# Attention in blocks of four heads with two beats, maxima in three rotating banks

### What is the reference?

```python
def _mha(x, w_in, b_in, w_out, b_out):
    B, S, E = x.shape
    H = NUM_HEADS
    hd = E // H
    qkv = x @ w_in.T + b_in
    q, k, v = jnp.split(qkv, 3, axis=-1)
    split = lambda t: t.reshape(B, S, H, hd).transpose(0, 2, 1, 3)
    q, k, v = (split(q), split(k), split(v))
    scores = jnp.einsum('bhqd,bhkd->bhqk', q, k) / jnp.sqrt(jnp.asarray(hd, x.dtype))
    attn = jax.nn.softmax(scores, axis=-1)
    out = jnp.einsum('bhqk,bhkd->bhqd', attn, v)
    out = out.transpose(0, 2, 1, 3).reshape(B, S, E)
    return out @ w_out.T + b_out
```

### What does the change do?

A step of one pair becomes a block of all four heads of a quad, with two beats. In each beat TensorE makes the scores of one pair and the maximum scores of the other pair of a block further on, the two on different rows of the array, and then half of the columns (or half of the pieces) of the context of the block before, in all four groups. The context starts when both pairs are exponentiated. Maxima run six blocks (twelve beats) ahead. Three banks in turn take maximum scores, turned maxima and averages; one bank takes context sums. Before the maxima are turned the queries are made again in the same bank, so that ScalarE copies all 128 rows in one instruction, in place of one small copy for each group. While nothing but maxima runs ahead of the first block, two filler matmuls go into each beat (one beat of some of these slots has a late pick of queries or keys in their place).

```diff
 RINGS = 4
-LAG = 3
 AHEAD = 6
 SOFTMAX_SCALE = float(HD) ** -0.5
 FILLERS = 14
+EARLY_FILLERS = 2
+BODY_FILLERS = 0
+SCORES, PEAKS, CONTEXT = 0, 4, 7
+PEAK_BANKS = 3
...
+class Ring:
+
+
+    def __init__(self, eng, ready, found):
+        self.eng, self.ready, self.found, self.uses = eng, ready, found, []
+
+    def take(self, signal, count):
+
+        n = len(self.uses)
+        if n < PEAK_BANKS:
+            self.eng.wait_ge(self.ready.sem, self.ready.at(self.found))
+        else:
+            before, number = self.uses[n - PEAK_BANKS]
+            self.eng.wait_ge(before.sem, before.at(number))
+        self.uses.append((signal, count))
+        return PEAKS + n % PEAK_BANKS
...
+                def peak_scores(b, pair):
+                    level, some = blocks[b].level, blocks[b].pieces
+                    if pair == 0:
 
                         for of in range(2):
-                            stacked(pe, max((p for p in picks if p.bundle is level.bundle and p.of == of and p.half <= g.quads[-1] // 2), key=lambda p: p.number))
-                    for half in range(2):
-
-                        pe.wait_ge(sig("peak_found").sem, sig("peak_found").at(2 * number - 1 + half))
-                        rows = slice(step.group(half) * ROWS, (step.group(half) + 1) * ROWS)
-                        for i, (quad, t) in enumerate(step.blocks):
-                            last = pe.matmul(ps[0:level.tile, PEAKS + half, i * level.seq:(i + 1) * level.seq], level.queries[rows, quad, level.at(t)],
+                            stacked(pe, max((p for p in picks if p.bundle is level.bundle and p.of == of and p.half <= some[-1][0] // 2), key=lambda p: p.number))
+                    for i, (quad, t) in enumerate(some):
+                        for half in range(2):
+                            group = 2 * pair + half
+                            number = 4 * b + group
+                            if i == 0:
+                                peak_bank[number] = ring.take(sig("peak_found"), number + 1)
+                            rows = slice(group * ROWS, (group + 1) * ROWS)
+                            last = pe.matmul(ps[0:level.tile, peak_bank[number], i * level.seq:(i + 1) * level.seq], level.queries[rows, quad, level.at(t)],
                                              level.keys[rows, quad, :], start=(i == 0), stop=True, skip_group_check=True)
-                        last.then_inc(sig("peak_scores").sem, 1)
-
-                def peaks_turned(g, slot):
+                            if i == len(some) - 1:
+                                last.then_inc(sig("peak_scores").sem, 1)
...
+                def queries_again(g):
+
+                    level = g.level
+                    bank = turn_banks[g.number] = ring.take(sig("peak_rows"), g.number + 1)
+                    for i, quad in enumerate(g.quads):
+                        to = ps[:, bank, i * level.seq:(i + 1) * level.seq]
+                        pe.matmul(to, k.picks[:, 0, quad, 0, :], level.bundle.high[:, 0, level.columns], start=(i == 0), stop=False, skip_group_check=True)
+                        pe.matmul(to, k.picks[:, 0, quad, 1, :], level.bundle.low[:, 0, level.columns], start=False, stop=False, skip_group_check=True)
...
+                    for i, (quad, t) in enumerate(blocks[b].pieces):
+                        for half in range(2):
+                            group = 2 * pair + half
+                            rows = slice(group * ROWS, (group + 1) * ROWS)
+                            last = pe.matmul(score_ps(b, pair, half)[:, i * level.seq:(i + 1) * level.seq], level.keys[rows, quad, level.at(t)],
                                              level.queries[rows, quad, :], start=(i == 0), stop=True, skip_group_check=True)
...
+                def context(b, part):
+                    level, own, pieces = blocks[b].level, blocks[b].sums, blocks[b].pieces
+                    if part == 0:
+                        if blocks[b] is own.first:
+
+                            pe.wait_ge(sig("bank_kept").sem, sig("bank_kept").at(own.number))
+                        pe.wait_ge(sig("probs").sem, sig("probs").at(2 * b + 2))
+                    if len(pieces) == 1:
+                        some, cut = pieces, slice(part * level.seq // 2, (part + 1) * level.seq // 2)
+                    else:
+                        half = len(pieces) // 2
+                        some, cut = pieces[part * half:(part + 1) * half], slice(0, level.seq)
+                    for quad, t in some:
+                        i, at = pieces.index((quad, t)), quad // 2 * level.seq if level.in_one else 0
+                        for pair in range(PAIRS):
+                            for half in range(2):
+                                group = 2 * pair + half
+                                values = level.spread[0:level.tile, t, quad * P + group * ROWS:quad * P + (group + 1) * ROWS]
+                                last = pe.matmul(ps[group * ROWS:(group + 1) * ROWS, CONTEXT, at + cut.start:at + cut.stop], values,
+                                                 probs[0:level.tile, (2 * b + pair) % RINGS, half, i * level.seq + cut.start:i * level.seq + cut.stop],
+                                                 start=(blocks[b] is own.first and part == 0 and i == 0), stop=True, skip_group_check=True)
+                    if part == 1:
+                        for _ in range(BODY_FILLERS * BANK // (2 * level.seq) if b + AHEAD < total else 0):
+                            last = pe.matmul(ps[:, CONTEXT, 0:2 * level.seq if level.in_one else BANK], k.blank[:, 0:P], k.blank[:, 0:2 * level.seq if level.in_one else BANK], start=False, stop=True, skip_group_check=True)
+                        last.then_inc(sig("context_sums").sem, 1)
...
+                peak_scores(0, 0)
                 for slot in slots:
-                    if 0 <= slot + LAG < total:
-                        scores(slot + LAG)
-                    for batch in batches_in[slot]:
-                        peak_scores(*batch)
+                    found = slot + AHEAD
+                    if 0 <= slot + 1 < total:
+                        scores(slot + 1, 0)
+                    if found < total:
+                        peak_scores(found, 1)
+                    if slot < 0 and slot not in late_picks:
+                        k.keep_warm(pe, ps[:, CONTEXT, :], EARLY_FILLERS)
                     for pick in late_picks.get(slot, ()):
                         picked(pick)
-                    for g in turned_in[slot]:
-                        peaks_turned(g, slot)
+                    if slot == total - 1:
+
+                        pe.wait_ge(sig("probs").sem, sig("probs").at(2 * total - 1))
+                        pe.wait_ge(sig("bank_kept").sem, sig("bank_kept").at(sums[-1].number))
+                        averaged(levels[-1], ps[:, SCORES, :], ps[:, SCORES + 1, :], (0,))
+                    if slot >= 0:
+                        context(slot, 0)
+                    if 0 <= slot + 1 < total:
+                        scores(slot + 1, 1)
+                    if found + 1 < total:
+                        peak_scores(found + 1, 0)
+                    if slot < 0:
+                        k.keep_warm(pe, ps[:, CONTEXT, :], EARLY_FILLERS)
+                    else:
+                        context(slot, 1)
+                    if slot in split_in:
+                        queries_again(split_in[slot])
+                        peaks_turned(split_in[slot])
                     if slot in averaged_in:
                         level = averaged_in[slot]
-                        bank = turn_bank(slot)
-                        pe.wait_ge(sig("bank_kept").sem, sig("bank_kept").at(banks_before(slot)))
-                        pe.wait_ge(sig("peak_rows").sem, sig("peak_rows").at(len(turned_groups)))
-                        pe.wait_ge(sig("normed").sem, sig("normed").at(len(averaged_levels)))
+                        bank = averaged_banks[level.n] = ring.take(sig("normed"), level.n + 1)
                         averaged(level, ps[:, bank, 0:level.seq], ps[:, bank, BANK // 2:BANK // 2 + level.seq], range(2))
...
-                def peak_rows_kept(g, slot):
+                def peak_rows_kept(g):
                     act.wait_ge(sig("peaks_turned").sem, sig("peaks_turned").at(g.number + 1))
-                    quads, _ = g.cut()
-                    for group in g.groups:
-                        rows = slice(group * ROWS, group * ROWS + PEAK_ROWS)
-                        of = ps[rows, turn_bank(slot), 0:len(g.quads) * g.level.seq].rearrange("p (q n) -> p q n", n=g.level.seq)
-                        last = act.activation(g.level.queries[rows, quads, :], of, ACT.Copy)
-                    last.then_inc(sig("peak_rows").sem, 1)
-
-                def exponentials(step):
-
-                    act.wait_ge(sig("context_sums").sem, sig("context_sums").at(step + 1 - RINGS))
```

(104 more changed lines are left out.)

103 lines of the change are left out of this document (37 added, 66 removed).

### Where does the old version spend its time?

How to read it: one execution, slowest core, us unless ns; L and a number is a source line. 1 busy time by engine, 2 the same in 40 slices (tenths; PEclk the granted TensorE clock), 3 DMA queues, 4 the chain that set the end, 5 groups by cost and what they waited for, 6 DMA issues and landing times. The chain is left out here.

```text
span 541.6 us, 6499 instructions; the slowest of 8 cores (535.1 to 541.6 us)
## 1 busy us (share of the span) xinstructions
PE 465.1 (86%) x2140; PEld 277.6 (51%) x2143; DVE 328.1 (61%) x629; ACT 289.9 (54%) x480; POOL 169.2 (31%) x150
## 2 busy tenths in 40 slices
PE   5797698889999979998887999999877989758886
PEld 3585476545333325685565643433244667335585
DVE  3864689456677414785355477663245998774565
ACT  2838356523567735555354676666344556334554
POOL 5413399430000001684200000000044999360264
PEclk9899799985699998999895599999988999987999
DMA  6900151100000000521000000000084672100064
GB/s 185 279 0 0 56 141 40 41 0 0 1 0 2 0 0 2 162 74 64 30 1 1 1 1 0 1 0 2 0 230 140 155 103 54 63 1 1 13 101 74
DMA packets 13825, 27.33 MB, mean 50 GB/s; under 512 B 1840, under 2 KB 4664, under 8 KB 13664
## 3 DMA queue, kind: packets, MB, share of 16 engines
q1 hardware_dynamic: 13792, 26.91, 19.4%
HBM read 26.69 MB, written 0.22 MB: 50 GB/s over the span
## 5 line engine op out<-in xcount | busy, mean ns | idle before, releaser
L1376 DVE TENSOR_REDUCE peak<-ps 128x1 f32<-128x512 f32 (+3 forms) x152 | 96.8, 678 | 58.9 <-PE ps L1119 58.9
L540 POOL TENSOR_TENSOR hl<-hw,hh 128x512 fp32r<-128x512 f32 (+1 forms) x76 | 105.1, 1402 | 51.7 <-ACT hh L442 51.7
L1287 ACT ACTIVATE probs<-ps 128x1024 f32<-128x1024 f32 (+1 forms) x76 | 76.4, 1011 | 40.6 <-PE ps L1153 39.8
L1172 PE MATMUL ps<-probs,spread 128*32 128x512 f32 (+3 forms) x384 | 83.1, 538 | 1.4 <-issue 1.3
L442 ACT ACTIVATE hh<-hw 128x512 fp32r<-128x512 f32 (+1 forms) x80 | 45.6, 570 | 51.8 <-DVE hw L505 50.7
L276 POOL TENSOR_TENSOR w_lo<-raw_weights,w_hi 128x768 fp32r<-128x768 f32 x13 | 23.8, 1841 | 155.9 <-DVE w_hi L263 154.7
L505 DVE TENSOR_TENSOR hw<-hw,row_ring 128x512 f32<-128x512 f32 (+1 forms) x60 | 58.2, 971 | 8.8 <-DMA row_ring<-expert_rows 7.0
L1119 PE MATMUL ps<-keys,queries 32*128 32x512 f32 (+3 forms) x192 | 55.6, 469 | 3.6 <-DVE peak L1376 3.6
L493 DVE TENSOR_TENSOR hw<-sg,u_ps 128x512 f32<-128x512 f32 (+1 forms) x80 | 48.2, 607 | 10.2 <-PE u_ps L376 5.8
L422 ACT ACTIVATE sg<-g_ps 128x512 f32<-128x512 f32 (+1 forms) x80 | 42.1, 528 | 11.4 <-PE g_ps L376 10.7
L1153 PEld LDWEIGHTS ps<-queries,keys 32*128 32x128 f32 (+1 forms) x192 | 18.4, 209 | 56.4 <-issue 34.9
(11 more groups left out here) (293 smaller groups left out, 778.2 us busy)
## 6 DMA issues: line engine op xcount, KB each, us to landing
row_ring<-expert_rows SPq DMA_DIRECT2D x37, 256.0 KB, 4.9
raw_weights<-in_mlp SPq DMA_DIRECT2D x20, 384.0 KB, 9.2
row_ring<-expert_rows SPq DMA_DIRECT2D x17, 128.0 KB, 5.9
mats_levels<-in_mats_levels SPq DMA_DIRECT2D x1, 1216.0 KB, 5.8
mats_mixing<-in_mats_mixing SPq DMA_DIRECT2D x1, 832.0 KB, 4.2
mats_first<-in_mats_first SPq DMA_DIRECT2D x1, 768.0 KB, 5.8
row_ring<-expert_rows SPq DMA_DIRECT2D x3, 192.0 KB, 4.5
picked_bf<-in_picks SPq DMA_DIRECT2D x1, 512.0 KB, 11.6
```

The source lines that it names most:

```text
L540: pool.tensor_tensor(hl[:, slot, :], hw[:, slot, :], hh[:, slot, :].bitcast(F32), ALU.subtract).then_inc(sig("h_lo").sem, 1)
L1172: last = pe.matmul(ps[group * ROWS:(group + 1) * ROWS, CONTEXT + bank.number % 2, at:at + level.seq], values, probs[0:level.tile, step % R ...
L1287: act.activation(probs[0:tile, step % RINGS, :, 0:used], ps[0:tile, at:at + 2, 0:used], ACT.Exp, scale=SOFTMAX_SCALE).then_inc(sig("probs" ...
L1376: dve.tensor_reduce(to, of, AX.X, ALU.max).then_inc(sig("peak_found").sem, 1)
```

### What were the times without the change?

| what | value |
|---|---|
| time, median of 3 | 545.62 us (543.71 to 546.71) |
| profiled execution, its own time | 543.39 us |
| its span on the slowest core | 541.6 us |
| TensorE matmul busy | 465.1 us (86%) |
| VectorE busy | 328.1 us (61%) |
| ScalarE busy | 289.9 us (54%) |
| mean granted TensorE clock, slowest core | 0.921 |
| first context matmul to last, first attention (32 steps) | 140.4 to 197.3 us |
| the same, second attention (44 steps) | 298.1 to 386.5 us |

### What was expected?

VectorE was to replace TensorE as the limit, saving 14 and 28 us in the two attention stages; a third of that 42 us lost to half clock leaves 28 us, so 517 us, range 503 to 536.

### What happened to the run time?

Run time went down by 4.8%.

The changed kernel took 521.1 us (median of 4, 514.9 to 523.6) beside 546.2 us of the kernel before; the ratio is 0.952, with a 95% interval of 0.940 to 0.963. So it is 25 us faster. The forecast was 517 us. Now and then one half of the chip's cores runs at a lower granted clock and some per cent longer, whatever the kernel; such executions are in the medians but not in the ratios.

A forecast was written before the change was run, and what follows sets the result against it.

The forecast's parts named there:

- gaps and drift: First stage of the old body: gaps and reductions drifting against the scores stretch 32 steps to 1.78 us each.
- The context of a beat falls from 1.05 to about 0.5 us and VectorE sets the pace at about 1.45 us.: Both attention bodies: half the columns per beat leave TensorE about 1.05 us, so VectorE's 1.29 us plus splits and hand-overs rules.
- The last 12 beats: End of each attention body: no maxima remain, so beats go at ScalarE's 1.02 us, about 1.15 us with gaps.
- The bodies get 14 and 28 us shorter.: First attention stage 43 us against 57, second 60 us against 88.
- Half of the beats run at half clock and a third of the 42 us is lost to it.: Both bodies: TensorE, idle a quarter of each beat, may stay low longer, at 1.75 us a beat; 28 us remain.
- Making the queries again, the copy of the one context bank and the longer run of maxima cost a few us.: Added work around turns, context sums and the lead of maxima, expected to lose a few us.
- The doubt about the clock: Largest doubt, in both bodies: TensorE may stay at half clock longer, where a beat costs 1.75 us with TensorE the limit.

### Why was the prediction right in its sum, and where its terms were off?

The main cause of the 25 us is the context in four column tiles. A beat is the scores of one pair of heads, the maximum scores of another pair and a share of the context. The context of a beat fell from 1.05 to 0.64 us, and TensorE's beat, 1.14 us where its trace was read, fell below the 1.22 us that VectorE needs for two maxima. With the context put back to two column tiles, and nothing else, the kernel took 540.3 us beside 521.1: 19 of the 25 us, or 17 if each is taken against the kernel before of its own session. The two bodies (first to last context matmul of an attention) grew from 40.9 and 65.0 to 48.1 and 75.6 us, against 56.9 and 89.4 us before.

The other 8.8 us of the first body's gain come from smaller things, which the trace of the kernel before shows (core 0, TensorE alone, four beats):

```profile
149.01 0.50 PE L1153 MATMUL ps<-queries,keys 32*128 32x512 f32 x2
149.35 0.39 PE L1119 MATMUL ps<-keys,queries 32*128 32x512 f32 x2
...
150.66 0.49 PE L1153 MATMUL ps<-queries,keys 32*128 32x512 f32 x2
150.67 0.96 PE L1119 MATMUL ps<-keys,queries 32*128 32x512 f32 x2
...
152.54 0.50 PE L1153 MATMUL ps<-queries,keys 32*128 32x512 f32 x2
152.54 0.53 PE L1119 MATMUL ps<-keys,queries 32*128 32x512 f32 x2
...
153.98 0.50 PE L1153 MATMUL ps<-queries,keys 32*128 32x512 f32 x2
154.32 0.64 PE L1119 MATMUL ps<-keys,queries 32*128 32x512 f32 x2
154.89 0.66 PE L1135 MATMUL ps<-ident_r,peak_parts 128*128 128x128 f32 x4
...
156.46 0.49 PE L1153 MATMUL ps<-queries,keys 32*128 32x512 f32 x2
```

Of these four beats two have scores (L1153) and maximum scores (L1119) on the same rows, and the maxima start 0.34 us late. In two (0.96 us and not 0.53, 0.64 us and not 0.39) TensorE stands until VectorE has read one of the two banks for maxima. From scores to scores the beats take 1.65, 1.88, 1.44 and, without the 0.59 us in which maxima are turned (L1135), 1.89 us: 1.1 us more in four beats than four times the shortest. Over the 22 beats with maxima in the body that is about 6 us, an estimate. The first two beats ran at 1.2 GHz: from the context at 140.37 us to the third at 145.53 they took 2.58 us each, about 2 us more for both than at 2.4 GHz, again an estimate; all eight cores had a mean granted clock of 0.95 or 0.96 in this body before, and 0.99 or 1.00 with two column tiles. The forecast put the difference between 1.55 us of work and 1.78 us a step down to gaps and drift; it is mostly these waits, rows and turned maxima.

The experiments agree in size. On top of two column tiles, at 2.4 GHz, two banks for maxima cost the first body 4 us (48.0 to 52.0) and scores on the rows of the maxima 3.7 us (to 51.7); in the second body it was 7.3 and 7.1 us. They don't divide the 8.8 us, though: with the rows put back every beat has both on the same rows, where the kernel before had that in two of four, and both put back together was not measured. In the second body the clock has a part as well: its first 20 us had a granted clock of 0.57 to 0.72 before, 0.74 to 1.00 after. Two banks together with two column tiles took 558.3 us, 12 more than the kernel before: its bodies are 4 and 7 us shorter than before, but its leads (from the first maximum scores to the first context) 9 and 10 us longer.

Point by point:

- *The context of a beat falls from 1.05 to about 0.5 us and VectorE sets the pace at about 1.45 us.* Right in kind. The context takes 0.64 us and not 0.5. In the first body VectorE stood only 1.1 us in 34 reductions, and 20 beats with maxima took about 24.5 us on core 0, 1.22 us each, below the 1.45 that was put in. The last 12 beats were put at 1.15 us; they took some 15.5 us, 1.3 us each; averages, turned maxima and the copy of the sums fall there. In the second body the beats with maxima took 1.54 us and the last 12 about 1.4 us (core 4), so that it came to 65 us and not 60.
- *The bodies get 14 and 28 us shorter.* 16.0 and 24.4 us on the mean of the cores, 40.4 against 42.
- *Half of the beats run at half clock and a third of the 42 us is lost to it.* This step missed, and in its direction too: in the bodies the mean granted clock was 0.95 or 0.96 (first) and 0.90 to 0.94 (second) before. After the change the first body ran at 1.0 on six cores (on three of them but for its first records) and at 0.81 on two, and the mean in the second was 0.92 to 1.00: higher than before on most cores, not lower. The loss of 15 us came from other places.
- *Making the queries again, the copy of the one context bank and the longer run of maxima cost a few us.* They were named but stood with nothing in the sum: 546 less 28 is already the 517 to 518 that was forecast. The leads grew by 4.5 and 6.5 us, 11 in all. On core 0, 26 reductions start before the first context matmul of the first attention, where 19 did before; at 0.65 us each the 7 more are about 4.5 us of VectorE's time. The leads run mostly at half clock, where TensorE does in order the maximum scores, two fillers (1.03 us) in most beats, the queries again (2.0 us for a group of the coarse levels) and the turn, and VectorE waits up to 2.9 us. Without the fillers the kernel took 524.7 us, within the spread of the 521.1: the first lead got 2 us shorter, the bodies 4 us longer. Another 3 us went into the experts between the two attentions, mostly on the two cores at 0.81.

The loss was forecast at 14 us for a wrong reason and came to 15, so that the total of 517 lies 4 us from the measured 521 by luck: what VectorE's pace gives (40 us in the bodies, 42 forecast) was right by its mechanism, what goes off it was not. The doubt about the clock was real, though: with maxima in two banks, or with scores and maxima on the same rows, the first body took 65 to 69 us on most cores at 1.2 GHz, against 44.5 and 41.1 us on cores of the same execution at 2.4 GHz, and the kernel took 568 and 569 us. In the changed kernel every core but the two at 0.81 came to 2.4 GHz before the first body or soon after its start; why it does so and the two others do not stays open.

### What carries over to other kernels?

When several small matmuls share the array, put side by side those that use different rows or columns, and count the tiles in use: the same columns took 1.05 us in two column tiles and 0.64 us in four. Then look at what the next engine needs: a third bank for its input was worth 4 to 7 us per stage here (both measured with two column tiles), as the producer in program order no longer stands for the reader. A shorter beat can also lose: read the granted clock of each core in every variant, since a body that enters at half clock may stay there, and it then costs more than the edit that caused it.

### What was not expected of the hardware?

- One program has two courses of a body. With scores and maxima on the same rows, core 7 came in at a granted clock of 1.0 and had 142 matmul records in 15 us; core 1 came in at 0.5 and had 84, for 68.7 us and not 41.1. TensorE counts as busy in the profile for 14.9 and 15.0 of 15 us, so that the busy share doesn't tell the two apart.
- The granted clock is not always 0.5 or 1.0. On cores 2 and 3 of the changed kernel's profiled execution it stood at 0.81 for most of the time from 130 to 270 us (core 3, 150 to 156 us below), and the context records took 438 ns each and not 379. The Trainium skill says in TensorE: Matmul & The Clock Gate, section What's actually happening, that the gate's own records have only half or full rate, and in section Seeing it yourself that a peak-current limit can take a whole die to 13/16 of the clock (81.2 %), a third state. By that the 0.81 agrees, the whole die does not: cores 0 and 1 of the same die had 1.00 in the first body. What put cores 2 and 3 there is open.

```profile
150.00:156.00 6.00, 6.00 (x60) 2.31 (x52) 5.94 (x10) 4.93 (x5) 0.00 (x0) 0.81 0.01 3
```
```profile
L1172 PE MATMUL ps<-probs,spread x256: 435/438/455, 141.0 to 184.4; 128*32 128x256 f32 x128
```

- Why the clock stays low in some bodies and rises in others wasn't settled: the leads of all these kernels begin at 0.5 or fall to it, and the same kernel's cores part ways there.
